# A three-layer interaction network on 32 tiles: another order of layers in the first rounds and of units in the last ones

## The edit

In round -1 layer 1 of tile 1 now goes ahead of layer 0 of tile 2 on VectorE, ScalarE and TensorE, as layer 1 of tile 0 already went ahead of layer 0 of tile 1 in round -2. In round -3 unit 0a is taken ahead of 0b. The factor of layer 2 for tile 0 (`factor2`, `direct1`, `factor2_swapped`) is made ahead of the factor of layer 1 for tile 1, and `copy_rep` of tile 2 moves behind the high parts of layer 1. In round 29 TensorE takes the unit 2e (three chunks) ahead of 2d (four). At the end the direct outputs of tile 30 are evicted ahead of the high parts 2b and 2d of tile 31. The loops of four engines start a round later, with the rounds at their ends written out.

```diff
 def units_of(steps, r):
     units = [u for u in steps if there(r + AHEAD[int(u[0])])]
-    return sorted(units, key=lambda u: u[0] != "1") if at(r, -2) else units
+    if at(r, -2) or at(r, -1):
+        units.sort(key=lambda u: u[0] != "1")
+    if at(r, FIRST):
+        units.sort()
+
+    if at(r, WHOLE) and steps is TAKEN:
+        i = units.index("2d")
+        units[i:i + 2] = ["2e", "2d"]
+    return units
...
 # VectorE
             def turn(t, half):
                 two, zero, one = there(t), there(t + 3), there(t + 2)
                 if two:
-                    form2(t, half)
+                    form2(t, half, carried=not at(t, 0))
...
-            for unit in ("0a", "0b"):
-                layer0(-3, unit)
-            low_parts(-3, "0a")
-            dve.wait_ge(x1_ready, 2)
-            form(-2, 0, "1b", x1)
...
-            sum01(-2, slice(0, HALF))
-            turn(-1, 1)
-            with dve.Fori(0, WHOLE - 2, 2) as t:
-                turn(t, 0)
-                turn(t + 1, 1)
-            turn(WHOLE - 1, 0)
+            def layer01(t, half):
+                dve.wait_ge(x1_ready, 2 * (t + 3))
+                form(t, half, "1b", x1)
+                dve.wait_ge(x1_swapped, 4 * (t + 3))
+                form(t, half, "1e", x1)
+                form(t, half, "1d", x1)
+                stacked_low_parts(t, "1s")
+                form(t, half, "1c", x1)
+                form(t, half, "1a", x1)
+                low_parts(t, "1c")
+                layer0(t, "0a")
+                layer0(t, "0b")
+                low_parts(t, "0a")
+
+            layer0(FIRST, "0a")
+            low_parts(FIRST, "0a")
+            layer0(FIRST, "0b")
+            layer01(-2, 0)
             sum01(-2, slice(0, HALF))
+            layer01(-1, 1)
+            sum01(-1)
+            turn(0, 0)
+            with dve.Fori(1, WHOLE - 1, 2) as t:
+                turn(t, 1)
+                turn(t + 1, 0)
             turn(WHOLE, 1)
...
 # TensorE
-                of_layer = [u for u in TAKEN if u[0] == unit[0]]
+                of_layer = [u for u in units_of(TAKEN, t) if u[0] == unit[0]]
...
-            for t in (-2, -1):
+            for t in (-2, -1, 0):
                 for unit in units_of(TAKEN, t):
                     contract(t, unit)
-            with pe.Fori(0, WHOLE) as t:
+            with pe.Fori(1, WHOLE) as t:
...
 # ScalarE
             def factor1(t):
                 wait_taken(t, "0a", ago=1)
+                act.wait_ge(native_used, count(TAKEN, t, "0b", of_kind(NATIVE), ago=1))
...
             def outputs2(t):
+                wait_taken(t, "2d")
                 wait_taken(t, "2e")
...
-            for unit in ("1b", "1s", "1d", "1c"):
-                high_parts(-2, unit)
-            act.wait_ge(own_lo_ready, count(OWN_LOWS, -2, "1s"))
-            copy_rep(1)
-            high_parts(-2, "0a")
-            act.wait_ge(prod_ready, count(FORMED, -2, "0b"))
-            copy_rep(2)
-            turn(-1)
-            with act.Fori(0, WHOLE - 1) as t:
+            def layer01(t):
+                for unit in ("1b", "1s", "1d", "1c"):
+                    high_parts(t, unit)
+                act.wait_ge(own_lo_ready, count(OWN_LOWS, t, "1s"))
+                copy_rep(t + 3)
+                high_parts(t, "0a")
+
+            layer01(-2)
+            factor2(-1)
+            direct1(-1)
+            factor2_swapped(-1)
+            factor1(-1)
+            direct0(-1)
+            factor1_swapped()
+            layer01(-1)
+            act.wait_ge(prod_ready, count(FORMED, -1, "0b"))
+            copy_rep(3)
+            turn(0)
+            with act.Fori(1, WHOLE - 1) as t:
                 turn(t)
...
+            outputs2(last - 1)
             high_parts(last, "2b")
             high_parts(last, "2d")
-            outputs2(last - 1)
             h1_outputs(0, 0)
```

More of the change, by code:

```diff
@@ L375, in turn @@
                     gather(t + 6, half, 0, EARLY)
-            with pool.Fori(0, WHOLE - 4, 2) as t:
-                for half in range(2):
-                    turn(t + half, half)
+            turn(0, 0)
+            with pool.Fori(1, WHOLE - 5, 2) as t:
+                turn(t, 1)
+                turn(t + 1, 0)
+            turn(TILES - 7, 1)
             turn(TILES - 6, 0, look_up=1)
@@ L491, in turn @@
                     reload_rotations(t, half)
-            with sp.Fori(0, WHOLE - 4, 2) as t:
-                turn(t, 0)
-                turn(t + 1, 1)
+            turn(0, 0)
+            with sp.Fori(1, WHOLE - 5, 2) as t:
+                turn(t, 1)
+                turn(t + 1, 0)
+            turn(TILES - 7, 1)
             for t in range(WHOLE - 3, TILES - 2):
@@ L633, in turn @@
                     form(t, half, "1a", x1)
-            for unit in ("0a", "0b"):
-                layer0(-3, unit)
-            low_parts(-3, "0a")
-            dve.wait_ge(x1_ready, 2)
-            form(-2, 0, "1b", x1)
[L641 to L650, removed]
-            sum01(-2, slice(0, HALF))
-            turn(-1, 1)
-            with dve.Fori(0, WHOLE - 2, 2) as t:
-                turn(t, 0)
-                turn(t + 1, 1)
-            turn(WHOLE - 1, 0)
+            def layer01(t, half):
[15 more added lines that the diff above has]
+            layer01(-2, 0)
+            sum01(-2, slice(0, HALF))
+            layer01(-1, 1)
+            sum01(-1)
+            turn(0, 0)
+            with dve.Fori(1, WHOLE - 1, 2) as t:
+                turn(t, 1)
+                turn(t + 1, 0)
             turn(WHOLE, 1)
@@ L943, in turn @@
                     factor2(t)
-                if second and not two:
-                    direct1(t)
-                    factor2_swapped(t)
                 if two:
@@ L950, in turn @@
                     high_parts(t, "0a")
-                if second and two:
+                if second:
                     direct1(t)
@@ L965, in turn @@
                     copy_rep(t + 4)
-            high_parts(-3, "0a")
+            high_parts(FIRST, "0a")
             factor1(-2)
```

## The computation

```python
e = stack([tbl_f[ids[:, f]] for f in range(39)], axis=1)      # (1024, 39, 16): one embedding of 16 per field

x0 = xk = e
for idx, (W, b) in enumerate(((w0, b0), (w1, b1), (w2, b2))):
    z = relu(einsum('bhd,bkd,hks->bsd', x0, xk, W) + b[None, :, None])     # 128 outputs per layer
    if idx != 2:
        xk = z[:, :64, :]                 # the next factor
        direct.append(z[:, 64:, :])
    else:
        direct.append(z)
logit = sum(concatenate(direct, axis=1), axis=-1)             # sum over the 16 dims: (1024, 256)

h = concatenate([logit, dense_ctx], axis=1)                   # (1024, 272)
h = maximum(h @ W_top1 + b_top1, 0.0)                         # 512
h = maximum(h @ W_top2 + b_top2, 0.0)                         # 256
y = h @ W_top3                                                # (1024, 1)
```

## The kernel as it stood

| what | value |
|---|---|
| time, median of 3 (lowest to highest) | 1249.72 us (1248.65 to 1251.22) |
| the profiled execution: time, span | 1251.52 us, 1249.7 us |
| granted TensorE clock, mean | 0.986 of full speed |
| TensorE busy (PE) | 1183.7 us, 95% of the span |
| VectorE busy (DVE) | 1125.9 us, 90% |
| GpSimd busy (POOL) | 978.8 us, 78% |
| ScalarE busy (ACT) | 820.9 us, 66% |

### Its profile

How to read it: one execution, slowest core, us unless ns; L and a number is a source line. 1 busy time by engine, 2 the same in 40 slices (tenths; PEclk the granted TensorE clock), 3 DMA queues, 4 the chain that set the end, 5 groups by cost and what they waited for, 6 DMA issues and landing times.

```text
span 1249.7 us, 14494 instructions
## 1 busy us (share of the span) xinstructions
PE 1183.7 (95%) x3982; PEld 751.6 (60%) x3982; DVE 1125.9 (90%) x702; ACT 820.9 (66%) x904; POOL 978.8 (78%) x457
## 2 busy tenths in 40 slices
PE   2666999999999999999999999999999999999889
PEld 1334666666666666666666666666666666666556
DVE  2656999999999999999999999999999999998883
ACT  1445676767666766777666767676667767676473
POOL 6638988888888888888888888888888888556440
PEclk9979999999999999999999999999999999999899
DMA  7972667655556777656556777555556776552100
GB/s 171 237 175 57 146 158 154 144 129 129 129 131 133 158 158 154 139 126 129 131 129 141 158 157 155 133 121 135 128 129 151 158 156 153 127 115 62 30 1 1
DMA packets 65550, 163.23 MB, mean 131 GB/s; under 512 B 20865, under 2 KB 38305, under 8 KB 53250
## 3 DMA queue, kind: packets, MB, share of 16 engines
q1 hardware_dynamic: 55298, 160.45, 57.0%
q0 software_dynamic: 10240, 2.64, 2.0%
HBM read 158.67 MB, written 4.20 MB: 130 GB/s over the span
## 4 chain that ended last, share of the span: by engine, by line
PE 85%; POOL 6%; DMA 3%; issue 2%; DVE 2%; ACT 1%; SPq 1%; POOLq 0%; ACTq 0%; DVEq 0%
PE ps L742 38%; PE ps L746 15%; PE ps L747 14%; PE ps L748 14%; POOL gathered L328 3%; POOL parts_lo L318 2%; DMA x_rows<-gathered 2%; PE ps L736 1%; PE ps L735 1%; DMA gathered<-table,rows_sb 1%; DVE prod L542 1%; ACT parts_hi L835 1%; ACT ps L832 1%; SPq L446 0%; DVE parts_hi L665 0%
## 5 line engine op out<-in xcount | busy, mean ns | idle before, releaser
L542 DVE TENSOR_TENSOR prod<-x_spread,ps 128x2048 f32<-128x2048 f32 (+1 forms) x384 | 718.0, 1925 | 19.8 <-POOL parts_lo L318 11.2
L318 POOL TENSOR_TENSOR parts_lo<-prod,parts_hi 128x2048 fp32r<-128x2048 f32 x128 | 586.9, 4597 | 144.1 <-ACT parts_hi L835 143.5
L835 ACT ACTIVATE parts_hi<-prod 128x2048 fp32r<-128x2048 f32 (+1 forms) x224 | 398.7, 1792 | 331.4 <-DVE prod L542 213.5
L742 PE MATMUL ps<-prod,w_sb 128*128 128x512 f32 x1216 | 551.8, 595 | 21.6 <-DVE prod L542 18.7
L328 POOL DMA_INDIRECT gathered<-table,rows_sb x320 | 389.2, 1216 | 89.0 <-issue 83.8
L746 PE MATMUL ps<-parts_lo,w_hi 128*128 128x512 f32 x832 | 380.4, 457 | 19.1 <-POOL parts_lo L318 17.5
L742 PEld LDWEIGHTS ps<-prod,w_sb 128*128 128x128 f32 x1216 | 231.1, 190 | 253.4 <-issue 228.7
L747 PE MATMUL ps<-parts_hi,w_lo 128*128 128x512 f32 x832 | 326.7, 393 | 0.0
L748 PE MATMUL ps<-parts_hi,w_hi 128*128 128x512 f32 x832 | 326.1, 392 | 0.0
L832 ACT ACTIVATE ps<-ps,b_sb 32x512 f32<-32x512 f32 (+1 forms) x384 | 247.7, 645 | 39.2 <-DVE prod L542 19.5
L746 PEld LDWEIGHTS ps<-parts_lo,w_hi 128*128 128x128 f32 x832 | 157.5, 189 | 93.9 <-POOL parts_lo L318 34.1
(11 more groups left out here) (57 smaller groups left out, 195.6 us busy)
## 6 DMA issues: line engine op xcount, KB each, us to landing
x_spread<-x_rows SPq DMA_DIRECT2D x256, 256.0 KB, 5.8
x_rot<-x_rows SPq DMA_DIRECT2D x32, 768.0 KB, 9.5
x_rot<-x_rows SPq DMA_DIRECT2D x32, 576.0 KB, 6.4
x_spread<-x_rows SPq DMA_DIRECT2D x128, 128.0 KB, 5.4
x_rot<-x_rows SPq DMA_DIRECT2D x32, 256.0 KB, 9.9
x_rep<-x_rows SPq DMA_DIRECT2D x32, 192.0 KB
x_rot<-x_rows SPq DMA_DIRECT2D x32, 192.0 KB, 6.8
gathered<-table,rows_sb POOLq DMA_INDIRECT x320
```

Source lines behind the costliest of these rows:

```text
L318: nc.gpsimd.tensor_tensor(parts_lo[:, i, 0:n, :], prod[:, slot(t, unit), 0:n, :], parts_hi[:, i, 0:n, :].bitcast(F32), ALU.subtract).then_ ...
L542: last = nc.vector.tensor_tensor(prod[:, slot(t, unit), c:c + m, :], left(c, m), right(c, m), ALU.mult)
L742: mm = nc.tensor.matmul(out_ps, w_native[:, c - native_first, :], prod[:, slot(t, unit), c - first, :], start=begin, stop=finish)
L835: return nc.scalar.activation(dst, src, ACT.Copy)
```

## On the chip

Change in run time: -1.5%.

The changed kernel took 1231.43 us (1230.89 to 1233.14, four runs), against 1249.22 us (1248.65 to 1251.22, four runs) for the kernel before: a ratio of 0.9847 (95% interval 0.9831 to 0.9862), 17.8 us less.

A forecast was written before the change was run, and what follows sets the result against it. TensorE is never idle between about 160 and 1150 us, so only filling and emptying can give time back: 8.4, about 2.8 and some 2 us sum to 13.2 us, giving 1236.5 us, in 1229 to 1244.

The forecast's parts named there:

- round -1: In filling, layer 1 of tile 1 first on TensorE; unit 2b starts near 117.7 instead of 126.10: 8.4 us less.
- round -3: Start of filling: no gain put down; longer serial steps cost 3 us in the 1253 us counter-case; slower 0.03.
- round 29: In emptying, 2e ahead of 2d frees place 1 for 1b's low part 12 matmuls sooner, about 2.8 us.
- the direct outputs: At the end, TensorE's wait at 1210.20: evicting them ahead gives some 2 us before mlp1 or VectorE binds.

## Afterwards

### Why the prediction was right, and what it sized wrongly

Rounds -3 to -1 fill the pipeline and rounds 29 to 31 empty it; "2b" or "0a" is a group of matmuls of layer 2 or layer 0 of a tile. The forecast was 1236.5 us (1229 to 1244) with 13.2 us won: 8.4 us in the first rounds, 2.8 us in round 29 and 2 us at the end. Measured were 1231.43 us, 17.8 us won. By the traces of the two kernels the parts are 7.6 us in round -1, 3.5 us in round -3, 3.7 us in round 29 and 3.1 us at the end, together 17.9 us.

**The main cause: TensorE's two long waits in the filling of the pipeline.** The kernel before stood 11.28 us for tile 2's rows from HBM and 8.74 us for a low part that GpSimd made only behind its gathers. Layer 1 of tile 1 needs neither, and with it ahead of layer 0 of tile 2 all waits in that stretch fell from 22.0 us (those two, and 0.90 and 1.09 between them) to 14.6 us (8.86, 0.75, 2.75 and 2.27). These 7.4 us are nearly all of the 7.6 us by which layer 2 of tile 0 gained on layer 1 of tile 0. With round -1 in its old order on all engines, and the rest of the change kept, the kernel took 1243.43 us, 12.0 us more than the changed kernel (10.5 us when each is taken against the kernel before that ran beside it). That is more than 7.6 because round -3's 3.5 us are lost with it: 11.1 us together. Both traces show GpSimd idle ahead of the low part of 1b of tile 1; this is its timeline in the kernel before, and then in the changed one:

```profile
95.55 9.14 POOL L318 TENSOR_TENSOR parts_lo<-prod,parts_hi 128x2048 fp32r<-128x2048 f32 x2 [18.55 <-ACT parts_hi L835]
```

```profile
80.15 4.54 POOL L326 TENSOR_TENSOR parts_lo<-prod,parts_hi 128x2048 fp32r<-128x2048 f32 x1 [8.56 <-ACT parts_hi L849]
...
108.53 9.11 POOL L326 TENSOR_TENSOR parts_lo<-prod,parts_hi 128x2048 fp32r<-128x2048 f32 x2 [1.91 <-ACT parts_hi L849]
```

It had idled 18.55 us and then had low parts and gathers one after the other; 10.0 us of that idling went. That its queue made the second wait is shown by one move: putting only tile 4's gathers into that idle time, in the kernel before, closed the second wait and took 8.5 us off (1242.2 us against 1250.68). So the second wait could also go without any new order of layers, for about the same gain; both together were not run. The Trainium skill, "PSUM — Partial Sum Buffer", section "Engine vs sequencer instructions", says that GpSimd's queue is strictly first in, first out. The trace before agrees: the high part of 2b was done at 108.0 (its row on ScalarE follows), and its low part began at 121.54, right behind the gathers.

```profile
106.11 1.92 ACT L835 ACTIVATE parts_hi<-prod 128x2048 fp32r<-128x2048 f32 x1
```

**The step that was mis-sized: round -3.** The prediction named two waits of TensorE in the filling and put nothing down for that of 4.51 us ahead of 0b of tile 0; it counted the new order of round -3 only as a risk that costs 3 us. It won. TensorE had waited for the second load of tile 0's rotations ahead of 0b; now it fills that wait with the nine matmuls of 0a, and runs 0b's eight in 3.70 us instead of 5.24. From VectorE's first product to layer 1 of tile 0 it took 21.81 us before, 21.84 us with the old order of 0b and 0a alone put back, and 18.27 us in the changed kernel. That is 3.5 us (3.1 to 4.6 us by the times of the run with the old order), the largest piece of the 4.6 us by which the forecast fell short. It counts only because layer 1 of tile 1 no longer waits for tile 2's rows. With round -1 in its old order, the sooner end of round -3 went into a longer wait for those rows, 14.31 us instead of 11.28.

**Right: the path and the size of round -1.** The forecast let layer 1 of tile 1 start 8.4 us after layer 0 of tile 1 had ended; it started 8.86 us after. It let 2b of tile 0 hang on TensorE's end of layer 0 of tile 2 and, 8.7 us behind it, on a factor, a high part and a low part, with GpSimd through its gathers by then. So it was: TensorE was through at 104.4 us and 2b came 8.7 us later, at 113.13, and GpSimd, done with its gathers at 106.6, waited 1.91 us for the high part. The forecast put 2b at 117.7; it came sooner because layer 1 of tile 0 had already won 5.4 us (round -3's order and an earlier landing of the first loads), which the forecast left out. Taken without that, 2b came 7.6 us sooner (13.0 less 5.4), against 8.4 foretold. Another 2.2 us came from matmuls of 2b at 0.23 us instead of 0.43, and most of it was given back by two waits of about 1 us for GpSimd.

**A little low: round 29.** The forecast was 2.8 us, the twelve matmuls by which the place comes free sooner; the rows give 3.7 us, and with the old order there the kernel took 1235.0 us, 3.6 us more (2.1 us when each is taken against the kernel before beside it). The wait shrank by 2.7 us (4.08 to 1.41). The surplus is the clock: behind 4.08 us of standing the next matmuls ran at the lower level, 0.43 us each, behind 1.41 us they did not, which is 2.4 us for unit 1b; a new wait of 1.07 us for the next low part takes about half of that back.

**A little low: the direct outputs.** The forecast gave 2 us, expecting the first matrix of the top network on TensorE (mlp1), or VectorE, to bind after that. In the changed kernel TensorE comes to 2c of the last tile straight from that matrix, so the whole wait went: with the eviction late again it was 2.95 us. The times of that pair are too wide to size it (1236.69 us, interval 0.9843 to 0.9918 of the kernel before); the traces of the kernel before and after give 3.1 us.

**The profile shows 20.3 us less and the times 17.8.** In the two profiled executions the first rotations landed 1.9 us apart (VectorE's first product at 31.72 and 29.85), though nothing that the diff reorders stands ahead of them. Where they landed in the executions that were not profiled is not known.

### What to carry to other kernels

While a pipeline fills, look at every engine that has waits and late work in one queue: GpSimd idled 18.55 us and then held up TensorE by 8.74 us, and work that does not depend on the late data, put first, uses that idling. A gain ahead of a fixed arrival is lost until the arrival is off the path: with tile 2's rows still next, layer 1 of tile 0 came 2.4 us sooner and the wait for the rows grew by 3.0 us. And where a wait goes, look at the matmuls behind it, which may change their clock.

### What had not been expected of the hardware

The clock behind a short wait was not the same from trace to trace. Ahead of unit 1e of tile 0 TensorE stood 2.90 us in the kernel before and 2.96 us in the changed one, and the six matmuls took 2.84 us and 5.49 us. Ahead of 2c of tile 31 it stood 2.96 us in the kernel before and 2.95 us with the direct outputs late again, and the eight matmuls took 3.70 and 5.22 us. In all seven traces together TensorE stood 2.74 to 2.97 us fourteen times in the first rounds and ahead of 2c of tile 31; behind eight of these waits the matmuls ran wholly or in part at the lower level (granted clock 0.50 to 0.70), behind six at the upper. So a microsecond or two of a single trace can be the clock's.

The first rotations landed between 29.85 and 32.15 us in seven profiled executions (29.85, 30.38, 30.39, 30.93, 31.43, 31.72, 32.15), with the same instructions ahead of them. The last load of them that unit 0a needs was issued at 24.76 us in the kernel before and at 24.94 us in the changed one, so the difference is in the load itself. Chance alone may not be the reason: the four kernels with the new round -1 are the four earliest (up to 30.93), the three without it the latest (from 31.43). No run here shows why.
